# Summing more of the softmax denominators elementwise, on two engines

### What does this kernel compute?

```python
Q = _split_heads(x, H)                       # H = 16, width 8
K = _split_heads(x @ Wk + bk, H)
V = _split_heads(x @ Wv + bv, H)             # width 32
mask = jnp.where(causal, 0.0, -jnp.inf)
scores = jnp.einsum('bhqd,bhkd->bhqk', Q, K) + mask
attn = jax.nn.softmax(scores, axis=-1)
o = jnp.einsum('bhqk,bhkd->bhqd', attn, V)
...
return x + jax.nn.gelu(o, approximate=False) @ Wf + bf
```

```python
x = x + _L0_attn_a_ref(_layernorm(x, axis=-1), ...)
x = x + _L0_ffn_ref(_layernorm(x, axis=-1), ...)
x = x + _L0_attn_b_ref(_layernorm(x, axis=-1), ...)
x = x + _L0_ffn_ref(_layernorm(x, axis=-1), ...)
```

### What was edited?

Every unit of layer b below the diagonal but the last is summed: 84 units instead of 60, of which 72 instead of 48 take an add (a job's first two share one). Each add is split: GpSimd does heads 0 to 2, VectorE head 3. VectorE does its part for unit t - 3 at the head of its step t, before that step's maxima. TensorE's closing matmul and ScalarE's reuse of a slot wait for both.

```diff
-SUMMED = [n for n, (j, kt) in enumerate(UNITS) if JOBS[j][0] == 1 and (kt % 3 != 2)
-          and kt < TPC * JOBS[j][1] - 1]
+SUMMED = [n for n, (j, kt) in enumerate(UNITS) if JOBS[j][0] == 1 and kt < TPC * JOBS[j][1] - 1]
+
+POOL_HEADS = 3
...
-            pool.tensor_tensor(prob_sum, first, probs[:, n % SLOTS, :, :], ALU.add).then_inc(a["summed"], 1)
+            heads = slice(0, POOL_HEADS)
+            pool.tensor_tensor(prob_sum[:, heads, :], first[:, heads, :], probs[:, n % SLOTS, heads, :], ALU.add).then_inc(a["summed"], 1)
...
             if ends and c >= 1:
                 pe.wait_ge(a["summed"], adds(n))
+                pe.wait_ge(a["summed_dve"], adds(n))
...
                 if had in SUMMED:
                     act.wait_ge(a["summed"], added_by(had))
+                    act.wait_ge(a["summed_dve"], added_by(had))
...
+        def dve_sum(dve, n):
+
+            j, kt = UNITS[n]
+            former = SUMMED[SUMMED.index(n) - 1]
+            dve.wait_ge(a["exp"], BASE[n + 1])
+            if UNITS[former][1] == 0:
+                dve.wait_ge(a["dens"], direct(FIRST[j]))
+                first = probs[:, former % SLOTS, :, :]
+            else:
+                dve.wait_ge(a["summed_dve"], adds(n))
+                first = prob_sum
+            heads = slice(POOL_HEADS, QUAD)
+            nc.vector.tensor_tensor(prob_sum[:, heads, :], first[:, heads, :], probs[:, n % SLOTS, heads, :], ALU.add).then_inc(a["summed_dve"], 1)
...
                 for e in AT.get(t - 2, ()):
                     dve_behind_second(dve, e)
+                if t - 3 in SUMMED and UNITS[t - 3][1] > 0:
+                    dve_sum(dve, t - 3)
                 for p in new[:1]:
                     dve_maxima(dve, p)
```

More of the change, by code:

```diff
@@ L479, in build @@
                  "projected x_done stored_out")
-        a = sems("scores exp kept summed pv dens sums_pv sums_den ring_full ring_free folded split max_split "
+        a = sems("scores exp kept summed summed_dve pv dens sums_pv sums_den ring_full ring_free folded split max_split "
                  "den_turned recip recip_short out_turned o placed0 placed1 placed2 placed3")
```

### What does the profiler show before the change?

How to read it: one execution, slowest core, us unless ns; L and a number is a source line. 1 busy time by engine, 2 the same in 40 slices (tenths; PEclk the granted TensorE clock), 3 DMA queues, 4 the chain that set the end, 5 groups by cost and what they waited for, 6 DMA issues and landing times.

```text
span 1217.1 us, 22152 instructions
## 1 busy us (share of the span) xinstructions
PE 1123.1 (92%) x7644; PEld 392.3 (32%) x7644; DVE 831.1 (68%) x2922; ACT 719.5 (59%) x1073; POOL 420.0 (35%) x414
## 2 busy tenths in 40 slices
PE   4899899999998999989999999999999899999998
PEld 2232224222243222422332225322244223422455
DVE  3887887978968987315787766877876877583112
ACT  8445575666656787664456455655645656566641
POOL 3431311321002300122233221863633756575830
PEclk9687999989999999976999999999999999999999
DMA  4515002110003100002001300040000000000000
GB/s 139 171 54 127 2 2 39 15 53 2 1 2 53 54 1 1 1 1 44 11 2 53 53 1 2 2 105 1 2 1 10 1 1 2 10 1 1 1 10 9
DMA packets 36224, 31.78 MB, mean 26 GB/s; under 512 B 4240, under 2 KB 35600, under 8 KB 36112
## 3 DMA queue, kind: packets, MB, share of 16 engines
q1 hardware_dynamic: 36112, 30.36, 10.5%
HBM read 16.33 MB, written 13.63 MB: 25 GB/s over the span
## 4 chain that ended last, share of the span: by engine, by line
PE 69%; issue 13%; DVE 8%; ACT 8%; DMA 0%; SPq 0%; POOL 0%; DVEq 0%; ACTq 0%
PE psum L824 17%; PE psum L806 13%; PE psum L783 8%; PE psum L930 8%; PE psum L939 8%; PE psum L843 6%; ACT probs L1031 5%; DVE above_out L1152 4%; DVE max_parts L1152 2%; PE psum L961 1%; PE psum L913 1%; PE psum L875 1%; PE psum L903 1%; PE psum L862 1%; PE psum L848 1%
## 5 line engine op out<-in xcount | busy, mean ns | idle before, releaser
L1152 DVE CUSTOM_DVE_ANT_0 above_out<-psum,above 128x512 bf16<-128x512 f32 (+3 forms) x1280 | 718.3, 608 | 259.7 <-PE psum L783 254.1
L1031 ACT ACTIVATE probs<-psum 128x512 f32<-128x512 f32 (+5 forms) x853 | 593.0, 716 | 455.1 <-PE psum L806 449.2
L783 PE MATMUL psum<-k_rows,q_rows 48*128 48x512 bf16 (+3 forms) x1280 | 378.5, 368 | 38.0 <-DVE max_parts L1152 26.6
L806 PE MATMUL psum<-q_rows,k_rows 51*128 51x512 bf16 (+3 forms) x1280 | 378.9, 365 | 17.9 <-ACT probs L1031 15.5
L806 PEld LDWEIGHTS psum<-q_rows,k_rows 51*128 51x128 bf16 x1280 | 96.3, 94 | 419.0 <-ACT probs L1031 237.2
L620 POOL TENSOR_SCALAR_AFFINE_SELECT probs<-probs 128x512 f32<-128x512 f32 x128 | 81.6, 638 | 368.6 <-ACT probs L1031 361.0
L634 POOL TENSOR_TENSOR k_rows<-k_rows,probs 128x2048 f32<-128x2048 f32 x36 | 163.5, 4540 | 38.2 <-ACT probs L1031 35.3
L824 PE MATMUL psum<-probs,va_mem 128*32 128x512 f32 (+3 forms) x1280 | 164.3, 588 | 2.3 <-ACT sums L1038 2.3
L824 PE MATMUL psum<-probs,v_b 128*32 128x512 f32 (+3 forms) x1280 | 151.9, 547 | 1.2 <-ACT sums L1038 1.0
L783 PEld LDWEIGHTS psum<-k_rows,q_rows 48*128 48x128 bf16 x1280 | 91.4, 95 | 137.0 <-DVE max_parts L1152 113.1
L1152 DVE DVE_READ_ACCUMULATOR2_ANT max_parts<- 128x1 f32 x1280 | 106.3, 83 | 0.1
(11 more groups left out here) (90 smaller groups left out, 638.4 us busy)
## 6 DMA issues: line engine op xcount, KB each, us to landing
q_rows<-rows_b_q SPq DMA_DIRECT2D x8, 384.0 KB, 5.8
k_rows<-rows_b_k SPq DMA_DIRECT2D x8, 384.0 KB, 9.3
rows_a_q<-hidden SPq DMA_DIRECT2D x4, 384.0 KB, 2.8
rows_a_k<-hidden SPq DMA_DIRECT2D x4, 384.0 KB, 3.3
q_rows<-rows_a_q SPq DMA_DIRECT2D x16, 96.0 KB, 2.3
k_rows<-rows_a_k SPq DMA_DIRECT2D x16, 96.0 KB, 2.3
w_sb<-in_w SPq DMA_DIRECT2D x2, 768.0 KB, 5.5
q_rows<-rows_a_q SPq DMA_DIRECT2D x4, 384.0 KB, 6.9
```

What stands on the lines that cost most here:

```text
L783: nc.tensor.matmul(bank[RING_BANK[e][0]][:, 0:w], q_rows[rows, (CHUNKS * layer + c) % 2, u, i * P:(i + 1) * P], k_rows[rows, key_slot(laye ...
L806: done = nc.tensor.matmul(bank[score_bank(n, h)][:, 0:w], k_rows[rows, key_slot(layer, kt // TPC), u, kt % TPC * P:(kt % TPC + 1) * P], q_ ...
L1031: nc.scalar.activation(probs[:, n % SLOTS, first:end, 0:w], psum[:, b:b + end - first, 0:w], ACT.Exp, scale=HD ** -0.5 if JOBS[j][0] == 0 ...
L1152: nc.vector.tensor_tensor_reduce(above_out[:, FREED[e] % 2, 0:w], bank[RING_BANK[e][0]][:, 0:w], mask, 1.0, -3e38, ALU.add, ALU.max, max_p ...
```

### What were the times without the change?

| | before |
|---|---|
| median of 3 runs | 1208.68 us (1205.72 to 1209.12) |
| the profiled execution | 1218.78 us, span 1217.1 us |
| TensorE matmul busy | 1123.1 us (92%) |
| VectorE busy | 831.1 us (68%) |
| ScalarE busy | 719.5 us (59%) |
| GpSimd busy | 420.0 us (35%) |
| chain of work that ended last | TensorE 69%, issue 13%, VectorE 8%, ScalarE 8% |

### What was predicted before the run?

The prediction took TensorE to bound layer b, busy 39.4 of 40 us in late stretches. Its terms, -25 us saved, +10 for VectorE's adds and +8 for GpSimd's lateness, gave about -7 us: 1202 us, range 1188 to 1217.

### Faster or slower?

New time over old: 1.0557, so slower.

The change makes the kernel slower: 1277.86 us (median of 4 runs, 1272.83 to 1280.55) against 1207.26 us before, ratio 1.0557 with a 95% interval of 1.0518 to 1.0596. The profiled execution took 1277.63 us.

The account below looks back on a forecast made before the run.

Parts of the forecast that it names:

- 25 us of ones matmuls saved on TensorE: Layer b: the ones matmuls of 24 full-width units, 1.06 us each, come off TensorE, 25 us.
- the load of VectorE's adds: Bare steps of layer b: about 20 of some 62 adds push the ring of banks, 0.5 us each, 10 us lost.
- GpSimd's lateness: GpSimd's sums, 3.4 us a unit against steps of about 3.4, have no slack; ScalarE waits, 8 us lost.
- a tensor_tensor of that size took 686 ns: Price of VectorE's 72 added adds of 128x512, taken from an earlier profile row: about 50 us of VectorE time.
- its strongest way to the other side: Most adds not hidden, 50 at 0.5 us, GpSimd's lateness 10 us: +10 us, 1219 us; chance of slower 0.28.
- The foreseen path, ScalarE waiting for GpSimd to free a slot of exponentiated scores: A 5 us norm ahead of a job's sums makes ScalarE wait 2 to 5 us in each of a few jobs.
- The prediction's own price for VectorE in a bare step: Bare steps: four maxima take 4 x 0.71 = 2.84 us of VectorE, more than the bare matmuls.
- The foreseen path, adds that delay VectorE's row maxima: Bare steps: an add of 0.69 us beside four maxima pushes the ring of banks; the maxima's weight loads already waited 45.0 us.

Follow-up runs that it names:

- the kernel with both parts out: Changed kernel with VectorE's adds left out and GpSimd's sums cut to 16 of 512 columns: 1204.53 us, ratio 0.9929 to the kernel before.

### Why was the prediction wrong?

I forecast 1202 us, a gain of 7, from three terms: 25 us of ones matmuls saved on TensorE, 10 us lost to the load of VectorE's adds, 8 us to GpSimd's lateness. The kernel took 1277.86 us against 1207.26.

**The main cause.** VectorE's adds read both inputs from SBUF, and such an instruction stands still until a sum that GpSimd is running ends; GpSimd was busy 248 of the 460 us between 700 and 1160 us. 41 of the 72 adds began during a sum. The 72 took 116.8 us (60 at a mean of 1583 ns, 12 at 1813 ns, single ones up to 3.9 us) instead of 72 x 0.67 = 48 us. With the add replaced by a reduction over the same data, one SBUF input and 0.68 us long, in the same place and beside GpSimd sums of the same length, the kernel took 1237.2 us: the blocking is worth 52 us by the ratios to the kernel before (1.0557 against 1.0123) and 41 us by the medians of all executions, of the 67 to 71 us lost. With GpSimd's sums cut to 16 of 512 columns and the adds kept, the adds took 0.69 us and the kernel 1211.7 us; with the adds left out and GpSimd's sums kept, it took 1226.7 us. The full loss takes both engines together.

**The step that failed: "a tensor_tensor of that size took 686 ns".** The row had the right shape and the wrong operands: that product reads one input from PSUM. It still takes 684 ns in the changed kernel, where the adds took 1.6 us in the mean. The prediction had no term for two engines blocking one another, also not in its strongest way to the other side, which ended at +10 us. A row of the kernel before that showed the blocking was not used: its SBUF-to-SBUF broadcast copy took 0.43 us (median) and up to 1.60 us beside a GpSimd sum.

**A second collision, not foreseen.** The broadcast copy of a job's reciprocals, SBUF to SBUF, meets the sum of the job's third unit, which the change adds. It took up to 3.7 us (26.3 us for the 16 copies) where it took at most 1.60 us before (11.2 us for the 16). With VectorE's adds left out the kernel took 1226.7 us; with the copy read from PSUM as well, of the denominators instead of their reciprocals, 1208.3 us. So this is worth 17 to 18 us, on a line that the diff doesn't touch.

**GpSimd's lateness, put at 8 us: near in size, by another path.** With VectorE's adds left out and that copy moved to PSUM, GpSimd's full sums cost 4 us by the medians and 7 by the ratios over sums of 16 columns (1208.3 and 1204.5 us), hardly more than the intervals. The foreseen path, ScalarE waiting for GpSimd to free a slot of exponentiated scores, was nearly empty: it waited 0.7 us for GpSimd's sums there, 0.4 with the short sums, and 0.5 in the changed kernel (2.4 before). What did wait was TensorE, 5.4 us of weight loads for the row maxima of a later job, which GpSimd splits in its turn behind the sums (none with the short sums). So the size was near by luck.

**VectorE's load, put at 10 us: near in size.** Beside cut-down GpSimd sums the adds cost 7 us by the medians (1211.7 against 1204.5) and 8 by the ratios; the reductions beside full sums cost 10 us by the medians and nothing by the ratios. The foreseen path, adds that delay VectorE's row maxima and so TensorE's next scores for them, is there: TensorE's weight loads for these scores waited 61.9 us for VectorE with the adds and 54.8 without them. A second one was not foreseen: ScalarE waited 11.1 us for VectorE's adds before it could overwrite a slot of exponentiated scores.

**The 25 us saved: too large.** With VectorE's adds left out and GpSimd's sums cut to 16 columns TensorE's busy time fell from 1123.1 to 1095.5 us, but the fewer matmuls brought only 4 us by the medians, 9 by the ratio (0.9929). That TensorE was over 95% busy made it look like the one bound. The prediction's own price for VectorE in a bare step (one with no projection or feed-forward work), 4 x 0.71 = 2.84 us of maxima, was too high: four full maxima start 0.61 us apart, about 2.45 us, and the busy times that I added overlap. Yet such steps were not set by the ones matmuls: from one multiplication with the values to the next, the five with four full maxima and ones matmuls took 3.06 to 3.14 us in the kernel before, and the three without ones matmuls in the kernel with both parts out took 2.88 to 3.07. So little of the 1.06 us that a unit's ones matmuls take came off there. The weight loads for the maxima still waited for VectorE about as long as before (41.3 us between 700 and 1160 us, 39.0 before). These are few steps; what sets their length, and where the rest of the other 16 us went, is not shown. Even without any collision the change would have had nothing to win: with GpSimd's sums cut down, a favour it does not get, it stood at 1.00.

**The parts added up.** By the ratios, in us: -9 for the saved matmuls, +7 for GpSimd's full sums, +17 for the blocked copy, 0 for instructions of 0.68 us in the place of the adds, and +52 for the blocking of the adds make the 67 us lost. The split holds for this order of taking the parts in. From the intervals I estimate that the first is uncertain by 5 us and the others by 7 to 11: the +7 is at the edge of the noise, the +52 far outside it.

**The clock made it worse.** Between 700 and 1160 us TensorE was granted 0.91 of its full speed, 1.00 before, 0.96 with the one-input reductions in place of the adds and 0.99 with the adds out and the copy read from PSUM. The matmuls of the values at full width took 679 ns in the mean there, 606 before. TensorE was busy 407.8 us there; at full clock the same work would be about 0.91 x 407.8 = 371 us, so an estimate of up to 37 us of the loss passes through the clock. I do not count it as a cause beside the others, since the clock came back as the waits fell away.

### What carries over to other kernels?

Price an instruction for VectorE from a row with the same operands in the same memories, and while GpSimd is busy: in these runs an add with two SBUF inputs (0.67 us alone, up to 3.9) and an SBUF-to-SBUF copy (0.43, up to 3.7) were blocked by GpSimd's elementwise sums, and a product or a copy with an operand in PSUM (0.69 us) or a reduction (0.68) was not. Look for it in the trace before the change: there the copy already took up to 1.60 us beside a sum. Before GpSimd is given more work, look at which VectorE instructions will now stand beside it, also on lines that the change doesn't touch; moving one operand to PSUM can be the cure (17 to 18 us here for one copy a job). And relief of an engine that is 96% busy can be worth little: here 4 to 9 us of 25.

### What was not expected of the hardware?

- Blocking is all or nothing: an add begun 0.13 us after a GpSimd sum took 3.84 us, one begun 1.96 us after took 2.02, each ending 0.54 us after the sum. GpSimd is held up too: its sums (the 60 that read the running sum) took 3598 ns in the mean beside the adds, 3453 beside the reductions.
- The broadcast copy of 128x512 float32 takes 0.43 us from SBUF alone, 0.69 from PSUM, up to 3.7 from SBUF beside a GpSimd sum.
- A reciprocal of 128x512 from PSUM takes 3.36 us, 4.9 times the 0.69 us of a copy of that size from PSUM.
